# Silu as one activation, full 128-row transposes, 128-token dt weights and new step lists in an eight-core vision tower

## The chip, the cores and the metric

The kernel runs on the 8 cores of one Trainium2 chip. Each core works on its own part of the batch, with no exchange between cores. The metric is device time in microseconds (us) of the slowest core.

## What is computed

128 images of 224 x 224 are cut into 196 patches of 768 values. One layer follows, in float32:

```python
h = patches @ W.T + b + pos                       # 192 channels
x = layernorm(h); xn = layernorm(x) * ln_w + ln_b
z, xBC, dt = split(xn @ in_proj_w)                # 384, 384 + 64 + 64, 6
xBC = silu(causal_conv1d(xBC, conv_w, conv_b))    # 4 taps; gives x, B, C
dt = softplus(dt + dt_bias); A = -exp(A_log)      # 6 heads of 64 channels, 64 states
y = selective_scan(x, dt, A, B, C) + x * D
y = y * silu(z); y = y * rsqrt(mean(y*y) + eps) * rms_w
y = (y @ out_proj_w) * sigmoid(xn @ gate_w + gate_b)
h = h + x + y @ out_w + out_b
x = layernorm(h)
h = h + shared(x) + sum_e combine[e] * routed_e(x)  # top 2 of 3 by sigmoid(x @ router_w)
# every expert: (silu(x @ gw) * (x @ uw)) @ dw, inner width 384
```

## The kernel before

Each core has 16 images, in 8 groups of 2 images, that is 392 tokens. Tokens are handled as three full tiles of 128 and a rest of 8; the rests of the 8 groups make one more tile of 64 rows, which is projected piece by piece (`FULL`, `MAIN`, `RESTS`). Float32 products are made of float16 high and low parts with several matmuls each.

A group passes three stages. FRONT: embedding (`embed0`, `embed1`), norms (`norm1`, `xn1`), transposes of the rows (`ta`, `tb`), projections into z (`z0` to `z2`), x (`x0` to `x2`), B and C (`bc`), gate (`ga`, `gb`) and `dt`, softplus in twelve small steps (`soft0` to `soft11`), convolution (`conv0` to `conv3`), `silu0` to `silu3`, the z products `sz0` to `sz2`, cumulated decays (`cum`, `cpart`). BACK: the scan (`g`, `cb0` to `cb5`, `w0` to `w5`, `xt0` to `xt3`, `y0` to `y2`), output projections (`oa`, `ob`, `gate`, `ow0`, `ow1`), second norm, transposes `t2a`, `t2b`, and `route`. LATE: the experts. A step `f0` to `f12` is one of 12 inner tiles (4 experts x 3 tiles of 128; `f12` only finishes tile 11): TensorE makes gate and up products (10 matmuls), ScalarE `ft = tanh(gate / 2)`, VectorE `ft = (ft + 1) * gate` (L1263), and in step `h` VectorE `fh = ft * up` (L1273); ScalarE and GpSimd split `fh` into `fh_hi` and `fh_lo`; the steps `d` are the down products.

The order of all this is written out by hand: `PROLOGUE` for the start, then turns t = 3 to 7 that walk `ORDER` with LATE of group t - 2, BACK of t - 1 and FRONT of t, then `EPILOGUE`. Each engine walks the same list and takes from it what it has to do, in that order (`walk`). Engines wait for each other by semaphores. SyncE issues the transfers in list order too. Three PSUM banks (`mix`) are handed round in list order among the steps that need one; two more pairs are for gate and up.

Silu is made with Tanh: silu(v) = 0.5 v (tanh(v/2) + 1). For the convolution, ScalarE writes `convt` (L723) and VectorE the product into `xs` (L1074) or `bs` and `cs` (L1081). For z, ScalarE writes `zb` (L732) and `zt` (L735), VectorE the product `zs` (L1123). The factors 0.5 are folded into other constants.

In the prologue ScalarE, GpSimd and VectorE also split the weights: the projection weights (`wproj`), the output weights (`wout`), and eleven pieces of expert weights (`piece0` to `piece10`), which pass through the buffers `ft`, `fh` and `acc`. `bias` is a set of float32 matmuls on the raw projection weights. These raw weights lie in `zb` and `zt` until they are split.

The dt product uses the tokens as weights, 98 of them at a time (half an image; L1350 to L1354, a helper that `route` calls too). The row transposes are L1400 for the rest rows and L1403 for the full tiles.

Of the kernel before, what the change touches and what calls it, by code (L numbers as in the profile page):

```python
# [112 lines left out]
def turn(t, stages=(EARLY, FRONT, BACK, LATE)):  # L113
# [15 lines left out]
    w3@0 soft0@1 w4@0 cb4@0 soft1@1 cb5@0 w5@0 s0@0 x0@1 y1@0 soft2@1 y2@0 s1@0 x1@1 s2@0 soft3@1 x2@1 oa@0 soft4@1
    ob@0 conv0@1 conv1@1 gate@0 soft5@1 silu0@1 z0@1 glow@0 soft6@1 ss@0 soft7@1 sz0@1 bc@1 silu1@1 ow0@0 ow1@0  # L130
    soft8@1 base@1 z1@1 conv2@1 z2@1 norm2@0 silu2@1 embed0@2 ga@1 gb@1 soft9@1 xn2@0 soft10@1 conv3@1 embed1@2
    t2a@0 soft11@1 sz1@1 silu3@1 t2b@0 cum@1 g0@1 norm1@2 f0@0 cpart@1 route@0 xn1@2 g1@1 keep@0 xt1@1 xt3@1 sz2@1
    xt2@1 h0@0 w0@1 comb0@0 comb1@0 comb2@0 cb0@1 f1@0 h1@0 comb3@0 cb1@1 ta@2 f2@0 tb@2 h2@0 comb4@0 cb2@1 w1@1
    w2@1 f3@0 cb3@1 dt@2 h3@0 soft0@2 w3@1 comb5@0 split@3 soft1@2 f4@0 xt0@1 cb4@1 d00@0 h4@0 w4@1 x0@2 f5@0
    comb6@0 soft2@2 h5@0 y0@1 comb7@0 y1@1 comb8@0 cb5@1 w5@1 f6@0 z0@2 soft3@2 x1@2 y2@1 s0@1 s1@1 x2@2 store@0
    s2@1 z2@2 conv0@2 h6@0 soft4@2 comb9@0 d01@0 f7@0 bc@2 z1@2 conv1@2 oa@1 soft5@2 ob@1 conv2@2 keep@1 soft6@2
    d10@0 h7@0 f8@0 gate@1 glow@1 h8@0 soft7@2 d11@0 soft8@2 ss@1 f9@0 ow0@1 ow1@1 h9@0 norm2@1 f10@0 f11@0 h10@0
    xn2@1 soft9@2 h11@0 d20@0 sz0@2 soft10@2 soft11@2 sz1@2 ga@2 silu0@2 gb@2 d21@0 cum@2 f12@0 t2a@1 silu1@2 t2b@1
# [3 lines left out]
    xt0@7 xt3@7 f0@6 cb0@7 h0@6 f1@6 comb0@6 h1@6 g1@7 g0@7 f2@6 cb1@7 h2@6 xt1@7 w0@7 f3@6 comb1@6 comb2@6 h3@6
    f4@6 cb2@7 comb3@6 w1@7 xt2@7 h4@6 d00@6 comb4@6 w2@7 w3@7 cb3@7 cb4@7 y0@7 f5@6 cb5@7 s0@7 w4@7 h5@6 y1@7 d01@6
    w5@7 f6@6 y2@7 comb5@6 h6@6 s1@7 s2@7 f7@6 h7@6 f8@6 comb6@6 ob@7 comb7@6 comb8@6 h8@6 comb9@6 oa@7 gate@7
    glow@7 f9@6 d10@6 ss@7 ow0@7 ow1@7 norm2@7 h9@6 store@6 f10@6 xn2@7 h10@6 keep@7 d11@6 f11@6 t2a@7 t2b@7 h11@6
# [1586 lines left out]
```

## Time and profile before

| | us |
|---|---|
| median of 3 runs | 551.74 (551.11 to 553.5) |
| the profiled execution | 552.56 |
| its span on the slowest core, core 2 | 550.8 |
| spans of the eight cores | 544.7 to 550.8 |
| busy on core 2: TensorE, VectorE, ScalarE, GpSimd | 494.5, 452.1, 345.8, 270.5 |

All rows are of core 2. Times in a row are us from the start of the span, or us of busy time, and mean lengths of one instruction in ns. PE is TensorE, PEld its weight loads, DVE VectorE, ACT ScalarE, POOL GpSimd. PEclk is the granted TensorE clock as a share of the full 2.4 GHz. Matmul lengths overlap: one matmul's length holds the next one's start, so the pace is read from the starts.

### The profile page before, as it was taken

Reading aid. Unit: us, or ns where it says so; the run is one execution under the profiler, and the core shown is the slowest. Engines: PE = TensorE matmul, PEld = TensorE weight load, DVE = VectorE, ACT = ScalarE, POOL = GpSimd, SP = SyncE. Lnnn points to the kernel's source line nnn. Section 1 sums busy time; section 2 is a strip of 40 time slices with the busy share of each in tenths; the row PEclk is TensorE's granted clock in tenths of the full one; section 3 lists DMA queues with packets and bytes.
Section 4 is the critical chain, followed back from the end, with each engine's and each line's share of the span. In section 5 each row is a group of like instructions: output and inputs, shape, how many; then the busy total and the mean of one; then the engine's idle time right before and its main releaser. Section 6 shows DMA issues by size and latency. Waiting matters only on the chain. (4 is left out here: it accounts for less than half of the span.)

```text
span 550.8 us, 12044 instructions; the slowest of 8 cores (544.7 to 550.8 us)
## 1 busy us (share of the span) xinstructions
PE 494.5 (90%) x4272; PEld 359.9 (65%) x4272; DVE 452.1 (82%) x1142; ACT 345.8 (63%) x801; POOL 270.5 (49%) x262
## 2 busy tenths in 40 slices
PE   0857568979999999999999999999999999998995
PEld 0754345756668766777677667866786676765664
DVE  2536788887999989998999899989989999966663
ACT  2027676768855876677766876688566857744331
POOL 8366446414933665256723773275423642562331
PEclk9995887899999999999999999999999999999999
DMA  8662302000000300030003000300010001000100
GB/s 215 211 200 59 116 1 87 23 1 1 1 2 23 109 1 2 2 129 2 1 2 129 2 3 1 130 2 1 1 45 2 2 1 43 3 2 0 52 2 26
DMA packets 7484, 22.52 MB, mean 41 GB/s; under 512 B 960, under 2 KB 1280, under 8 KB 7424
## 3 DMA queue, kind: packets, MB, share of 16 engines
q1 hardware_dynamic: 7424, 21.75, 12.1%
q8 instruction: 35, 0.57, 0.5%
q14 instruction: 25, 0.20, 0.1%
HBM read 16.88 MB, written 2.41 MB: 35 GB/s over the span
## 5 line engine op out<-in xcount | busy, mean ns | idle before, releaser
L602 POOL TENSOR_TENSOR fh_lo<-fh,fh_hi 128x384 f16<-128x384 f32 (+1 forms) x96 | 93.7, 980 | 91.2 <-ACT fh_hi L811 90.7
L1635 PE MATMUL down<-down_hi,fh_hi 128*128 128x192 f16 (+1 forms) x300 | 74.2, 247 | 4.9 <-DVE acc L1287 2.6
L1637 PE MATMUL down<-down_hi,fh_lo 128*128 128x192 f16 (+1 forms) x300 | 73.8, 246 | 0.0
L1636 PE MATMUL down<-down_lo,fh_hi 128*128 128x192 f16 (+1 forms) x300 | 73.8, 246 | 0.0
L1054 DVE SCALAR_TENSOR_TENSOR conv<-xpad,cols,conv 128x392 f32<-128x392 f32 x96 | 69.5, 725 | 4.7 <-ACT conv L679 2.4
L1263 DVE SCALAR_TENSOR_TENSOR ft<-ft,gate 128x384 f32<-128x384 f32 (+1 forms) x96 | 53.4, 557 | 20.2 <-ACT ft L804 19.9
L804 ACT ACTIVATE ft<-gate 128x384 f32<-128x384 f32 (+1 forms) x96 | 47.3, 493 | 32.7 <-PE gate L1619 32.1
L811 ACT ACTIVATE fh_hi<-fh 128x384 f16<-128x384 f32 (+1 forms) x96 | 50.6, 527 | 16.8 <-DVE fh L1273 16.6
L1273 DVE TENSOR_TENSOR fh<-ft,up 128x384 f32<-128x384 f32 (+1 forms) x96 | 53.3, 556 | 0.9
L780 ACT ACTIVATE decay<-mix,ncum 98x196 f32<-98x196 f32 x96 | 41.0, 427 | 16.2 <-PE mix L1498 15.5
L1115 DVE SCALAR_TENSOR_TENSOR wgt<-decay,gm 98x588 f32<-98x588 f32 x48 | 41.4, 876 | 5.0 <-ACT decay L781 4.2
L569 POOL TENSOR_TENSOR y<-y,zs 128x392 f32<-128x392 f32 x24 | 26.0, 1096 | 31.3 <-DVE y L1135 28.4
L1635 PEld LDWEIGHTS down<-down_hi,fh_hi 128*128 128x128 f16 (+1 forms) x300 | 29.5, 98 | 14.4 <-DVE acc L1287 7.9
L530 POOL TENSOR_TENSOR pat_lo<-patches,pat_hi 128x1152 f16<-128x1152 f32 x15 | 35.7, 2397 | 6.0 <-ACT pat_hi L628 5.3
L1287 DVE SCALAR_TENSOR_TENSOR acc<-down,comb,acc 128x192 f32<-128x192 f32 (+1 forms) x75 | 28.5, 410 | 10.7 <-PE down L1637 10.5
L551 POOL TENSOR_TENSOR base<-base,rowc 128x576 f32<-128x576 f32 (+1 forms) x8 | 12.1, 1510 | 49.5 <-ACT base L696 49.5
L723 ACT ACTIVATE convt<-conv 128x392 f32<-128x392 f32 x32 | 16.9, 528 | 28.3 <-DVE conv L1054 28.3
L781 ACT ACTIVATE decay<-mix,ncum 98x98 f32<-98x98 f32 x96 | 33.5, 349 | 0.0
L1615 PE MATMUL gate<-fa_hi,wga_hi 128*128 128x384 f16 (+1 forms) x96 | 32.0, 333 | 1.6 <-DVE fh L1273 1.6
L1619 PE MATMUL gate<-fb_gate,wgub_lo 128*128 128x384 f16 (+1 forms) x96 | 31.8, 331 | 0.0
L1615 PE MATMUL up<-fa_hi,wua_hi 128*128 128x384 f16 (+1 forms) x96 | 31.8, 331 | 0.0
L1616 PE MATMUL up<-fa_hi,wua_lo 128*128 128x384 f16 (+1 forms) x96 | 31.8, 331 | 0.0
(293 smaller groups left out, 1611.8 us busy)
## 6 DMA issues: line engine op xcount, KB each, us to landing
patches<-in_patches SPq DMA_DIRECT2D x16, 576.0 KB, 6.3
...
```

Of the source, the lines that this page charges most:

```text
L602: gp.tensor_tensor(fh_lo[:, e % 2, k, c], fh[:, (t - 1) % 2, c], fh_hi[:, e % 2, k, c], ALU.subtract).then_inc(flo_ready.sem, 1)
L780: A(decay[:, h % 2, s, 0:TOKENS], ps[0:H, t0:t0 + TOKENS], ACT.Exp, bias=ncum[:, 2 * s, h:h + 1])
L804: A(ft[:, t % 2, c], gate_ps[t % 2][:, c], ACT.Tanh, scale=0.5).then_inc(ft_ready.sem, 1)
L811: A(fh_hi[:, e % 2, k, c], fh[:, (t - 1) % 2, c], ACT.Copy).then_inc(fhi_ready.sem, 1)
L1054: ins = V.scalar_tensor_tensor(out, xpad[:, k, :, tap:tap + TOKENS], col["conv_w"][:, TAPS * k + tap:TAPS * k + tap + 1], out, ALU.mult, A ...
L1115: V.scalar_tensor_tensor(wgt[:, h, :, :].rearrange("p s n -> p (s n)"), decay[:, h % 2, :, :].rearrange("p s n -> p (s n)"), 1.0, gm[:, :, ...
L1263: V.scalar_tensor_tensor(ft[:, t % 2, c], ft[:, t % 2, c], 1.0, gate_ps[t % 2][:, c], ALU.add, ALU.mult).then_inc(fg_ready.sem, 1)
L1273: V.tensor_tensor(fh[:, t % 2, c], ft[:, t % 2, c], up_ps[t % 2][:, c], ALU.mult).then_inc(fh_ready.sem, 1)
L1615: M(out[w], gua_hi[w][:, cols], fa_hi[:, c], start=True, stop=False, skip_group_check=True)
L1635: M(out, hi, down_hi[:, w], start=(k == 0), stop=False, skip_group_check=True)
L1636: M(out, hi, down_lo[:, w], start=False, stop=False, skip_group_check=True)
L1637: ins = M(out, lo, down_hi[:, w], start=False, stop=(k == NF - 1), skip_group_check=True)
```

## The change

- z: one Silu activation from PSUM to `zs` instead of Identity, Tanh and a VectorE product. `sz` steps are gone.
- Convolution: Silu from `conv` straight to `xs`, or in two half-height activations to `bs` and `cs`. `convt` and the `silu` steps are gone.
- Experts: gate tiles 5 to 11 use one Silu and no VectorE product; tiles 0 to 4 keep Tanh and the product. (There are 12 gate tiles; the thirteenth step has none.)
- Constants take up the factors of 2; in `soft10` an addition becomes one instruction that multiplies and adds.
- Row transposes take whole 128 x 128 blocks, the rest tile too; dt uses 128 tokens as weights, of which 98 count. Tails of the buffers are zeroed for this.
- The raw projection weights get memory of their own.
- `ORDER`, `PROLOGUE` and `EPILOGUE` are written anew.

```diff
 ORDER = """
-    comb0 embed0 embed1 cb0 norm1 f0 cb1 h0 xt0 f1 h1 xn1 comb1 g0 g1 w0 w1 f2 cb2 h2 w2 f3 comb2 xt2 xt3 split xt1
-    h3 f4 cb3 comb3 d00 h4 f5 ta w3 tb y0 h5 w4 cb4 f6 w5 cb5 x0 dt comb4 d01 soft0 store z0 conv0 y1 y2 soft1 comb5
-    s0 s1 soft2 h6 comb6 comb7 sz0 comb8 x1 s2 f7 soft3 h7 soft4 comb9 z1 f8 x2 oa conv1 ob gate soft5 h8 f9 silu0
-    d10 glow soft6 ss bc soft7 h9 d11 soft8 soft9 conv2 ow0 ow1 soft10 f10 z2 norm2 soft11 h10 f11 xn2 h11 d20 cum
-    f12 ga d21 silu1 t2a sz1 t2b d30 silu2 cpart gb route conv3 sz2 base d31 silu3 keep
+    embed0 embed1 norm1 cb0 f0 cb1 xt2 h0 f1 xn1 h1 g1 g0 comb0 store w0 w1 f2 h2 cb2 w2 f3 xt3 xt1 split xt0 h3 f4
+    ta comb1 tb cb3 h4 comb2 w3 f5 d00 dt y0 comb3 y1 h5 soft0 comb4 w4 soft1 cb4 w5 soft2 cb5 s0 soft3 d01 f6 x0 z1
+    comb5 comb6 comb7 soft4 y2 s1 s2 h6 soft5 f7 x1 comb8 x2 keep f8 conv0 oa h7 soft6 conv1 f9 comb9 h8 h9 gate d10
+    ob gb glow bc soft7 ss conv2 d11 ow0 ow1 soft8 f10 norm2 f11 h10 xn2 f12 h11 d20 ga soft9 soft10 z2 soft11 d21
+    cum t2a t2b d30 z0 cpart base conv3 route d31
 """.split()
...
 PROLOGUE = """
-    wproj@0 piece0@0 bias@0 piece1@0 embed0@0 embed1@0 piece2@0 piece3@0 piece4@0 norm1@0 piece5@0 xn1@0 ta@0 wout@0
-    piece6@0 tb@0 dt@0 split@1 x0@0 soft0@0 soft1@0 z0@0 piece7@0 soft2@0 x1@0 piece8@0 soft3@0 conv0@0 soft4@0
...
+    piece0@0 wproj@0 embed0@0 piece1@0 piece2@0 piece3@0 embed1@0 norm1@0 bias@0 xn1@0 piece4@0 ta@0 piece5@0 wout@0
+    piece6@0 tb@0 split@1 dt@0 soft0@0 x0@0 x1@0 soft1@0 z1@0 soft2@0 soft3@0 z2@0 gb@0 conv0@0 soft4@0 x2@0 conv1@0
+    piece7@0 soft5@0 bc@0 soft6@0 soft7@0 conv2@0 piece8@0 base@0 soft8@0 soft9@0 z0@0 conv3@0 soft10@0 soft11@0
+    embed0@1 embed1@1 cum@0 piece9@0 split@2 piece10@0 xt1@0 xt3@0 cpart@0 cb0@0 ga@0 norm1@1 g0@0 cb1@0 g1@0 xn1@1
...
 """.split()
...
+TANH_TILES = (0, 1, 2, 3, 4)
...
+        w1_raw = sb("w1_raw", [128, 2 * W1_COLS])
+        w1a_raw, w1b_raw = w1_raw[:, 0:W1_COLS], w1_raw[:, W1_COLS:2 * W1_COLS]
...
+            def silu_conv(g, k):
...
+                    A(xs[:, k, :].rearrange("p (s t) -> p s t", s=SEQS), conv[:, k, :, :], ACT.Silu).then_inc(silu_ready.sem, 1)
+                    return
...
+                for n, dst in enumerate((bs, cs)):
+                    ins = A(dst[0:STATE, :].rearrange("p (s t) -> p s t", s=SEQS), conv[n * STATE:(n + 1) * STATE, k, :, :], ACT.Silu)
+                ins.then_inc(silu_ready.sem, 1)
...
             def project_z(g, k):
...
-                A(zb[:, k, :], mix(u, g)[:, 0:T], ACT.Identity, bias=pbias[:, n:n + 1],
-                  scale=1.0 / WSCALE).then_inc(act_front.mark(), 1)
-                act.wait_ge(act_front.sem, act_front.now())
-                A(zt[:, k, :], zb[:, k, :], ACT.Tanh, scale=0.5).then_inc(emptied.sem(u, g), 1)
+                A(zs[:, k, :], mix(u, g)[:, 0:T], ACT.Silu, bias=pbias[:, n:n + 1],
+                  scale=1.0 / WSCALE).then_inc(emptied.sem(u, g), 1)
...
-                    A(ft[:, t % 2, c], gate_ps[t % 2][:, c], ACT.Tanh, scale=0.5).then_inc(ft_ready.sem, 1)
+                    if t in TANH_TILES:
+                        A(ft[:, t % 2, c], gate_ps[t % 2][:, c], ACT.Tanh, scale=0.5).then_inc(ft_ready.sem, 1)
+                    else:
+                        A(ft[:, t % 2, c], gate_ps[t % 2][:, c], ACT.Silu).then_inc(ft_ready.sem, 1)
...
-                        nc.tensor.transpose(mix(u, g)[0:width, t:t + RESTS], src[0:RESTS, FULL, c:c + width], ident[0:RESTS, 0:RESTS])
+                        nc.tensor.transpose(mix(u, g)[:, t:t + 128], flat[:, FULL * MODEL + c:FULL * MODEL + c + 128], ident[:, :])
...
-                        ins = nc.tensor.transpose(mix(u, g)[0:width, j * 128:j * 128 + m], src[0:m, j, c:c + width],
+                        ins = nc.tensor.transpose(mix(u, g)[:, j * 128:j * 128 + m], flat[0:m, j * MODEL + c:j * MODEL + c + 128],
                                                   ident[0:m, 0:m])
...
-                    t = slice(j * H, (j + 1) * H)
-                    ins = five_rows(mix(u, g)[0:H, j * HEADS:(j + 1) * HEADS],
+                    t = slice(j * H, j * H + 128)
+                    ins = five_rows(mix(u, g)[:, j * HEADS:(j + 1) * HEADS],
```

Steps in which ScalarE now uses Silu: `z`, `conv`, and `f5` to `f11`. Steps in which it uses Exp, before and after: `bias`, `soft0`, `cb0` to `cb5`, `route`. All other functions of ScalarE are Tanh, Copy, Identity and Square.

In the lists not shown the last Exp step of group 1 before `f5@0` is `cb4@1`, and `route@1` is the first after `f6@0`. In `EPILOGUE`, `f5@6` follows `cb5@7`, then come `route@7` and `f5@7`.

## Rows read from the trace of the kernel before

**Rows 1.** Page, part 1: busy us (share of the span) xinstructions by engine.

```profile
PE 494.5 (90%) x4272; PEld 359.9 (65%) x4272; DVE 452.1 (82%) x1142; ACT 345.8 (63%) x801; POOL 270.5 (49%) x262
```

**Rows 2.** Stretches: length, busy us (instructions) by engine, PEclk, DMA, GB/s.

```profile
0.00:45.00 45.00, 21.03 (x123) 19.27 (x124) 20.19 (x43) 11.16 (x17) 26.99 (x37) 0.94 0.64 193
45.00:165.00 120.00, 100.97 (x793) 68.89 (x792) 99.27 (x240) 85.04 (x190) 61.96 (x47) 0.87 0.10 33
165.00:452.00 287.00, 283.45 (x2595) 209.18 (x2594) 264.97 (x691) 203.72 (x487) 142.52 (x139) 1.00 0.08 28
452.00:551.00 99.00, 89.04 (x767) 62.60 (x765) 67.70 (x173) 45.84 (x110) 39.02 (x40) 1.00 0.05 18
```

**Rows 3.** The same view of two consecutive turns.

```profile
226.87:284.24 57.37, 56.72 (x521) 41.89 (x520) 52.64 (x138) 41.32 (x99) 29.30 (x29) 1.00 0.09 32
284.24:341.61 57.37, 56.72 (x521) 41.89 (x520) 52.65 (x138) 41.31 (x99) 29.30 (x29) 1.00 0.10 32
```

**Rows 4.** Waits of PE: us in total, times, longest us.

```profile
PE gate L1332 <- DMA zt<-in_w: 16.4, 1, 16.4
PE mix L1400 <- ACT rows L705: 8.0, 2, 7.5
PE mix L1341 <- ACT zt L735: 6.0, 1, 6.0
```

**Rows 5.** Timeline of PE, prologue: start us, us, what, [idle before].

```profile
16.43 0.56 PE L1332 MATMUL gate<-cols,zb 128*128 128x1 f32 x2 [16.43 <-DMA zt<-in_w]
26.24 0.49 PE L1336 MATMUL gate<-zt,cols 64*98 64x6 f32 x2
26.66 0.34 PE L1370 MATMUL mix<-tok_hi,pat_hi 128*128 128x192 f16 x1
43.31 0.36 PE L1400 MATMUL mix<-ident,rows 64*128 64x64 f32 x1 [7.54 <-ACT rows L705]
```

**Rows 6.** Timeline of VectorE in the prologue.

```profile
12.47 3.30 DVE L864 TENSOR_TENSOR pat_lo<-patches,pat_hi 128x1152 f16<-128x1152 f32 x1 [3.68 <-ACT pat_hi L628]
20.87 0.21 DVE L885 CAST identb<-ident 128x128 bf16<-128x128 f32 x1
```

**Rows 7.** Timeline of PE: transposes, dt and route.

```profile
284.24 0.85 PE L1403 MATMUL mix<-ident,rows 128*128 128x128 f32 x6
308.08 0.27 PE L1400 MATMUL mix<-ident,rows 64*128 64x64 f32 x1
309.38 0.55 PE L1513 MATMUL mix<-wgt,xdt 98*64 98x196 f32 x4
313.36 0.17 PE L1350 MATMUL mix<-w1a_hi,xa_hi 128*98 128x6 f16 x1
314.22 0.19 PE L1354 MATMUL mix<-w1b_lo,xb_hl 128*98 128x6 f16 x1
344.90 0.16 PE L1350 MATMUL mix<-ra_hi,fa_hi 128*128 128x3 f16 x1
345.25 0.16 PE L1354 MATMUL mix<-rb_lo,fb_hl 128*128 128x3 f16 x1
```

**Rows 8.** Lines of VectorE: xcount | busy us, mean ns | idle before.

```profile
L1074 DVE SCALAR_TENSOR_TENSOR xs<-convt,conv 128x392 f32<-128x392 f32 x24 | 18.4, 765 | 0.2 <-ACT convt L723 0.2
L1123 DVE SCALAR_TENSOR_TENSOR zs<-zt,zb 128x392 f32<-128x392 f32 x24 | 14.8, 615 | 0.2 <-ACT zt L735 0.2
L1263 DVE SCALAR_TENSOR_TENSOR ft<-ft,gate 128x384 f32<-128x384 f32 x84 | 45.9, 547 | 12.9 <-ACT ft L804 12.7
```

**Rows 9.** ScalarE by line and shape, the same columns.

```profile
L723 ACT ACTIVATE convt<-conv 128x392 f32<-128x392 f32 x32 | 16.9, 528 | 28.3 <-DVE conv L1054 28.3
L732 ACT ACTIVATE zb<-mix,pbias 128x392 f32<-128x392 f32 x24 | 13.9, 579 | 5.2 <-PE mix L1345 5.1
```

**Rows 10.** Timeline of ScalarE from the start.

```profile
0.79 1.28 ACT L628 ACT_TABLE_LOAD   x1 [0.79 <-PEq L1717]
8.31 1.16 ACT L628 ACTIVATE pat_hi<-patches 128x1152 f16<-128x1152 f32 x1 [6.24 <-DMA patches<-in_patches]
```

More of the change, by code:

```diff
@@ L104, in stage_of @@
     return FRONT
-OTHER_STEPS = ("s", "glow", "norm", "soft", "conv", "silu", "w", "gate", "split", "store", "base", "sz", "xn", "keep")
+OTHER_STEPS = ("s", "glow", "norm", "soft", "conv", "w", "gate", "split", "store", "base", "xn", "keep")
 MIX_BANKS = 3
@@ L129 @@
[L129 to L138, printed above, removed]
@@ new lines @@
+    xt2@0 w0@0 xt0@0 keep@0 w1@0 cb2@0 w2@0 ta@1 tb@1 y0@0 cb3@0 dt@1 cb4@0 w3@0 soft0@1 cb5@0 w4@0 s0@0 soft1@1
+    soft2@1 x0@1 w5@0 y1@0 soft3@1 z0@1 y2@0 s1@0 z2@1 s2@0 x1@1 conv0@1 z1@1 oa@0 soft4@1 conv1@1 soft5@1 gate@0
+    ob@0 x2@1 bc@1 soft6@1 soft7@1 soft8@1 glow@0 soft9@1 ss@0 conv2@1 base@1 soft10@1 ow0@0 ow1@0 ga@1 soft11@1
+    conv3@1 gb@1 norm2@0 embed0@2 xt3@1 xn2@0 cum@1 embed1@2 cpart@1 t2a@0 t2b@0 norm1@2 g0@1 cb0@1 g1@1 f0@0 xt0@1
+    w0@1 cb1@1 route@0 xn1@2 xt2@1 comb0@0 xt1@1 cb2@1 w1@1 comb1@0 h0@0 f1@0 y0@1 ta@2 h1@0 tb@2 f2@0 w2@1 h2@0
@@ new lines @@
+    store@0 w3@1 comb2@0 cb3@1 dt@2 f3@0 s0@1 h3@0 x0@2 soft0@2 soft1@2 cb5@1 comb3@0 y1@1 comb4@0 f4@0 cb4@1
+    soft2@2 h4@0 comb5@0 w4@1 w5@1 soft3@2 f5@0 s1@1 comb6@0 d00@0 comb7@0 x1@2 soft4@2 h5@0 y2@1 s2@1 f6@0 x2@2
+    soft5@2 keep@1 conv0@2 z1@2 soft6@2 d01@0 f7@0 oa@1 soft7@2 ob@1 f8@0 h6@0 soft8@2 conv1@2 h7@0 gate@1 comb8@0
+    comb9@0 bc@2 h8@0 glow@1 ss@1 d10@0 split@3 ow0@1 d11@0 ow1@1 soft9@2 f9@0 h9@0 f10@0 gb@2 norm2@1 h10@0
+    soft10@2 z2@2 f11@0 xn2@1 h11@0 soft11@2 d20@0 cum@2 f12@0 t2a@1 d21@0 t2b@1 base@2 z0@2 d30@0 cpart@2 conv2@2
@@ L140 @@
+    ga@2 conv3@2 route@1 d31@0
 """.split()
 EPILOGUE = """
[L142 to L145, printed above, removed]
@@ L146 @@
-    d20@6 route@7 f0@7 comb0@7 f12@6 h0@7 d21@6 comb1@7 f1@7 d30@6 h1@7 f2@7 store@7 d31@6 h2@7 f3@7 h3@7 f4@7 h4@7
-    f5@7 h5@7 d00@7 f6@7 comb2@7 comb3@7 comb4@7 d01@7 comb5@7 h6@7 comb6@7 f7@7 f8@7 h7@7 comb7@7 comb8@7 comb9@7
-    h8@7 d10@7 f9@7 d11@7 h9@7 f10@7 d20@7 h10@7 f11@7 h11@7 d21@7 d30@7 d31@7 f12@7
+    xt2@7 xt3@7 xt0@7 f0@6 h0@6 cb0@7 g1@7 f1@6 g0@7 h1@6 store@6 w0@7 w1@7 cb1@7 comb0@6 comb1@6 f2@6 h2@6 comb2@6
+    keep@7 w2@7 comb3@6 cb2@7 cb3@7 xt1@7 comb4@6 f3@6 comb5@6 h3@6 cb4@7 w3@7 comb6@6 f4@6 cb5@7 w4@7 h4@6 comb7@6
@@ new lines @@
+    y0@7 w5@7 f5@6 d00@6 y1@7 y2@7 s0@7 s1@7 d01@6 f6@6 h5@6 s2@7 h6@6 f7@6 f8@6 oa@7 h7@6 comb8@6 gate@7 ob@7 h8@6
+    comb9@6 glow@7 d10@6 ss@7 ow0@7 ow1@7 norm2@7 f9@6 f10@6 h9@6 xn2@7 d11@6 f11@6 h10@6 d20@6 h11@6 t2a@7 t2b@7
+    f12@6 d21@6 f0@7 route@7 d30@6 h0@7 f1@7 h1@7 comb0@7 f2@7 comb1@7 h2@7 d31@6 comb2@7 f3@7 h3@7 comb3@7 comb4@7
+    f4@7 comb5@7 f5@7 comb6@7 h4@7 comb7@7 comb8@7 d00@7 h5@7 f6@7 comb9@7 d01@7 f7@7 h6@7 d10@7 f8@7 h7@7 d11@7
+    f9@7 h8@7 h9@7 f10@7 h10@7 d20@7 f11@7 h11@7 d21@7 store@7 d30@7 d31@7 f12@7
@@ L281, in build @@
         base = sb("base", [128, TILES, MODEL])
[L282 to L283 removed]
+        rows1_all, rows2_all = sb("rows", [128, TILES * MODEL + KB]), sb("rows2", [128, TILES * MODEL + KB])
+        rows1, rows2 = (x[:, 0:TILES * MODEL].rearrange("p (j n) -> p j n", j=TILES) for x in (rows1_all, rows2_all))
         stats, small = sb("stats", [128, TILES, 6]), sb("small", [128, 6, TILES])
@@ L491, in _ @@
             gp = nc.gpsimd
-            fills = ((ident, 0.0), (upper, 1.0), (causal, 0.25), (ones, 1.0), (power, -0.5), (pick, 0.0), (cpt, 0.0),
+            fills = ((ident, 0.0), (upper, 1.0), (causal, 1.0), (ones, 1.0), (power, -0.5), (pick, 0.0), (cpt, 0.0),
                      (xpad, 0.0))
@@ L516, in _ @@
             gp.memset(fb_up[0:KB, :], 0.0).then_inc(s_const, 1)
+            pool.wait_ge(s_const, CONSTS - 3)
+            for tail in (xa_hi[:, T:T_WIDE], xa_lo[:, T:T_WIDE], xb_hl[:, T:T_WIDE]):
+                gp.memset(tail, 0.0).then_inc(s_const, 1)
             pool.wait_ge(s_const, CONSTS)
@@ L1311, in _ @@
                 steps[f"y{n}"] = lambda g, n=n: y_out(g, n)
-                steps[f"sz{n}"] = lambda g, n=n: gate_z(g, n)
-            for t in range(FTILES + 1):
+            for t in TANH_TILES:
                 steps[f"f{t}"] = lambda g, t=t: expert_gate(g, t)
```

121 lines of the change are left out of this document (48 added, 73 removed).

## The prediction

> **What bounds the kernel now.** I read the busy shares first, then the span cut into stretches, then two single turns, then the waits and the timeline of the prologue. TensorE is busy 494.5 us of 550.8 and VectorE 452.1; ScalarE has 345.8 [rows 1]. The shares hide stages with different limits, so I cut the span at 45, 165 and 452 us [rows 2]. From 165 to 452 us TensorE is busy 283.45 of 287 us at the full clock. Two consecutive stretches of 57.37 us hold the same 521 matmuls and the same 138 VectorE instructions [rows 3]: this is the turn, and the 287 us are five of them. In a turn TensorE is idle 0.65 us, VectorE 4.7 us, ScalarE 16.1 us. So TensorE sets the turn, with VectorE close behind, and what shortens VectorE alone can give back little there. Before 165 us it is different: TensorE is idle 24.0 us up to 45 and 19.0 us from 45 to 165, and the clock there is 0.87 on average [rows 2]. The three long waits of TensorE are all in the prologue [rows 4]: 16.4 us for the projection weights, 7.5 us for the normalised rows, 6.0 us for a z step of ScalarE. After 452 us it is idle 10.0 us.
>
> **The sum goes against the profiled execution's 552.56 us**, which is 0.8 us above the median of the runs, 551.74.
>
> **1. dt with 128-column weights.** The 20 matmuls of a group's dt have 98-column weights: from 313.36 to 314.22 lie 19 steps, 45 ns each. route is the same form with 128 columns: 14 steps from 344.90 to 345.25, 25 ns each [rows 7]. Twenty steps save 0.40 us a group, 3.2 us over eight. Bounds: 0 and 5 (in the prologue the steps run at the half clock).
>
> **2. Full-block transposes.** Rows of tile 3 are transposed as a 64-row block with a different shape than its neighbours. The eight transposes of a ta/tb step take 309.38 - 308.08 = 1.30 us. The six of t2a, all on 128 rows, take 0.85 us of which the last one's own length is 0.27: 0.116 us a step [rows 7]. Eight such steps are 0.93 us, so 0.37 us a group, 3.0 us over eight. Half of the blocks in t2a have 64 weight columns and the other half 128, and they keep the same pace, so the wider output costs nothing. The Trainium skill (TensorE: Matmul & The Clock Gate, "Weight-path perf modes — Fast Weight Load (FWL) and DoubleRow") says that weights load fast when there are 128 of them and the type is not FP32. The dt weights are f16 and fit; the transposes are f32, so by that rule alone this item would give 0 and the sum would be 3.0 us smaller. The row of the 64-row block is what I go by.
>
> **3. The bias products move behind the embedding.** Now they hold TensorE from 16.43 to 26.66 us, 10.2 us, before the first embedding matmul [rows 5]. What that matmul needs is there earlier: VectorE ends the low half of the patches at 15.8 us [rows 6]. The embedding then takes until 43.31 - 7.54 = 35.8 us, 9.1 us, and TensorE idles 7.54 us for the rows of xn1. In the new list embed0, embed1 and norm1 stand ahead of bias, so the bias products fill that idle time: embedding from 13.9 (its first 12 matmuls need only the high half) to 23.0, bias to 33.2, then some 3 us for VectorE's small bias steps and four row activations of some 0.55 us (estimate from [rows 9]), transposes at 36 us. That is 7 us. I take 6.6, because VectorE's split of the output weights still has to come between. The weight splits of VectorE (done at 21.1 us [rows 6]) stay ahead of its embedding additions and end before they are needed. Bounds: 2, if GpSimd's four weight pieces now ahead of norm1 make its power late, and 10.2. That the raw weights get their own memory changes no wait on this path.
>
> **4. VectorE's relief.** A group loses three xs products (765 ns), the two half-height ones of bc (priced as the 547 ns ones), three z products (615 ns) and seven of twelve ft products (547 ns; the code has 12 gate tiles, and tiles 5 to 11 change): 2.30 + 1.09 + 1.85 + 3.83 = 9.1 us [rows 8]. The softplus scaling moves within instructions and costs nothing. In a turn this leaves VectorE 43.6 of 57. TensorE can only take the idle 0.65 us and small gaps inside what the view counts as busy (after route's last step of 25 ns, say). I take 0.7 us a turn, 3.5 us for five; bounds 0 and 2 us a turn. In 45 to 165 us VectorE loses the front work of two groups and the experts of one, 2 x 5.2 + 3.8 = 14 us out of 99, where TensorE is idle 19.0 us: I take 5 us. After 452 us, 10.0 us of idle: 1.5 us, of which the last tile's missing product is 0.6.
>
> **5. ScalarE's side.** It loses three z copies a group (579 ns [rows 9]) and gains half an activation pair for bc (528 ns). The question is Silu's table. The trace has one table load, 1.28 us, for Exp, Tanh, Copy, Identity and Square together [rows 10]; no row shows where Silu lies. If it doesn't lie with Exp, a load falls at each change between them in ScalarE's order. Walking the new lists I count 29: six in the prologue (z1@0, cb0@0, z0@1, cb0@1, f5@0, route@1), four in each of five turns (f5, soft0, f6, route), three in the epilogue. 29 x 1.28 = 37 us; per turn 5.1. ScalarE then has 41.3 - 1.7 + 0.5 + 5.1 = 45.2 of 57 us: it stays behind TensorE. The one load of the trace ran 6 us ahead of its activation, which was still waiting for data [rows 10], so I expect many to run in ScalarE's waits. Queued behind the load at f5 are ft of tile 5 and fh_hi of tile 4; behind soft0's, the decays of heads 4 and 5; behind f6's, x0 and z1, whose banks TensorE wants back. TensorE has other work listed between: ahead of f8, the first to wait for tile 6, stand the up products of f6, x0, z1, y2 and all of f7. I charge 1 us, in the prologue, where cb0 is on the path of the first scan; bounds 0 and 37.
>
> The Trainium skill (ScalarE: Activation LUTs, "What ACT_TABLE_LOAD costs") gives 1283 ns for the load, as the row has it, and 1380 ns more of drain, 2.66 us a switch: 77 us for 29, or 10.6 a turn. ScalarE would have 51 of 57 us, and the charge would be nearer 2 to 3 us.
>
> **Sum:** 3.2 + 3.0 + 6.6 + 3.5 + (5 - 1) + 1.5 = 21.8 us. 552.6 - 21.8 = 530.8, against the median 530.
>
> **Rivals.**
> A. *Forecast, 530 us (its own range 521 to 538), chance 0.58.*
> B. *TensorE paces everything, VectorE's relief gives nothing.* Only items 1 to 3 count: 552.6 - 12.8 = 539.8, 539. For it: TensorE's 0.65 us of idle a turn. Against: the prologue's idle time. 0.20.
> C. *Table loads stand on the path.* Each load that delays a gate tile or a decay is passed on to TensorE, 1.28 us a piece. With all 29 and items 1 to 3 it ends at 552.6 - 12.8 + 37.2 = 577; with 20 exposed at 565. It decides (slower than before) from 10 exposed loads on if VectorE's relief gives nothing, from 17 on if it does. For it: four loads a turn where VectorE already waited for ft (12.9 us over the span [rows 8]). Against: 16 us of idle ScalarE a turn. 0.14. With the skill's 2.66 us, 5 to 8 exposed loads would be enough.
> D. *Silu lies with Exp and Tanh, no further load.* Then 529, in A's range; 0.03.
> E. *The new order of the lists costs what the items give:* a mix bank is handed on late in each turn, 2 to 3 us. 548 to 553; 0.05.
>
> **Chances.** The measurement tells 0.5% (2.8 us) from no change. Faster: A, B and D, less a little: 0.80. Same: E: 0.05. Slower: C and the rest: 0.15. The range reaches from A's lower end over B: 519 to 549; it leaves out C, most of E and a bit below.
>
> **What the profile after would show.** The turn, 57.37 us, should be 56.6 by items 1 and 2 and 55.9 with the relief; dt steps 25 ns, ta/tb 0.93 us. The first transposes start near 36 us instead of 43.3. VectorE's busy time falls by 70 us, ScalarE's rises by 28 us with 30 table loads of 1.28 us. If C holds, the turn is above 57.4 and TensorE waits for fh or mix banks behind ft or decay. The prediction is wrong if the turn lengthens, or if the first transposes don't come earlier because GpSimd's power is late.

## The result, and the profile after

The changed kernel takes 525.55 us (median of 4 runs, 523.92 to 526.82), the kernel before 551.49 us beside it. The ratio is 0.952, 95% interval 0.949 to 0.956: 26 us less. The forecast was 530, 519 to 549. In five executions of the variants below (573 to 611 us) cores of one die had a lower granted clock than the rest, and these are left out of all medians and ratios.

The page's busy shares, which answer to [rows 1]:

```profile
PE 477.1 (91%) x4272; PEld 357.6 (68%) x4272; DVE 415.8 (80%) x1022; ACT 376.9 (72%) x814; POOL 274.7 (53%) x267
```

VectorE has 120 instructions fewer but only 36 us less work, where 70 were forecast. ScalarE has 31 us more.

The span in stretches, against [rows 2] (length, busy us and instructions by engine, granted clock, DMA share, GB/s), then one turn of the same kernel, against [rows 3] (the next one is the same within 0.01 us):

```profile
0.00:36.00 36.00, 19.34 (x124) 17.34 (x124) 19.47 (x44) 11.32 (x17) 24.96 (x41) 0.89 0.74 216
36.00:152.00 116.00, 97.34 (x833) 69.34 (x834) 98.70 (x227) 90.25 (x194) 64.50 (x53) 0.89 0.14 42
152.00:431.00 279.00, 276.60 (x2602) 211.44 (x2600) 244.21 (x618) 227.25 (x499) 150.30 (x139) 1.00 0.08 29
431.00:522.20 91.20, 83.79 (x719) 59.48 (x717) 53.37 (x137) 48.10 (x107) 34.98 (x36) 1.00 0.05 19
```

```profile
207.94:263.78 55.84, 55.24 (x520) 42.29 (x520) 49.06 (x124) 45.85 (x100) 31.00 (x28) 1.00 0.09 33
```

This turn is 1.53 us shorter than before, and TensorE's busy time in it 1.48. Not all five are like it: the first takes 57.2 us (57.3 before), the next three 55.8 or 55.2, the last 55.2 on every core. Full clock and a busy TensorE hold from 152 to 431 us, as they did from 165 to 452. To see where the 26 us come from, both kernels are cut at the same instruction, the first transpose of t2a, as medians over the eight cores: t2a of the second group starts at 148.7 us instead of 167.0, the five turns from there take 279.8 us instead of 286.7, and from t2a of the seventh group to the end it is 91.6 us instead of 94.0. So 18 us of the gain lie in the prologue, 7 in the turns, 2.4 at the end (27.6 in sum: medians over the cores of one execution of each, so they need not add up to the 26 of the slowest core).

The waits of TensorE, against [rows 4] (us in total, times, longest), and its timeline in the prologue, against [rows 5]:

```profile
PE mix L1358 <- ACT pat_hi L633: 11.9, 1, 11.9
PE mix L1445 <- DVE dta L1041: 5.3, 1, 5.3
PE mix L1390 <- ACT rows L710: 3.0, 1, 3.0
PE mix L1329 <- DVE gated L1132: 1.7, 4, 0.4
```

```profile
11.94 0.32 PE L1358 MATMUL mix<-tok_hi,pat_hi 128*128 128x192 f16 x1 [11.94 <-ACT pat_hi L633]
23.51 0.38 PE L1320 MATMUL gate<-cols,w_raw 128*128 128x1 f32 x2
30.27 0.49 PE L1324 MATMUL gate<-w_raw,cols 64*98 64x6 f32 x2
33.72 0.48 PE L1390 MATMUL mix<-ident,rows 128*128 128x128 f32 x1 [2.96 <-ACT rows L710]
```

TensorE starts 4.5 us earlier, with the embedding; the bias products run from 23.5 to 30.8 us; 3.0 us of waiting for the rows are left of 7.5; and the first transposes start at 33.7 instead of 43.3.

Transposes and dt, against [rows 7]:

```profile
172.15 0.29 PE L1390 MATMUL mix<-ident,rows 128*128 128x128 f32 x1
173.05 0.33 PE L1488 MATMUL mix<-cumpart,pick 96*98 96x392 bf16 x1
```

```profile
288.08 0.17 PE L1338 MATMUL mix<-w1a_hi,xa_hi 128*128 128x6 f16 x1
288.56 0.17 PE L1342 MATMUL mix<-w1b_lo,xb_hl 128*128 128x6 f16 x1
```

Eight transposes take 0.90 us (1.30 before), and 19 dt steps 0.48 us, 25 ns each (45 before).

ScalarE's table loads by the line they stand ahead of (count, busy us, mean ns, idle before):

```profile
L820 ACT ACT_TABLE_LOAD x13 | 16.7, 1283 | 0.2
L833 ACT ACT_TABLE_LOAD x7 | 9.0, 1283 | 0.1
L779 ACT ACT_TABLE_LOAD x5 | 6.4, 1283 | 0.1
L747 ACT ACT_TABLE_LOAD x2 | 2.6, 1283 | 0.0
L793 ACT ACT_TABLE_LOAD x2 | 2.6, 1283 | 0.0
L633 ACT ACT_TABLE_LOAD x1 | 1.3, 1283 | 0.8 <-PEq L1707 0.8
```

There are 30, 38.5 us: the one of before and the 29 counted, at the price expected. Two of them in ScalarE's timeline, and then the next pair of decays:

```profile
286.55 0.34 ACT L794 ACTIVATE decay<-mix,ncum 98x98 f32<-98x98 f32 x1
286.91 1.28 ACT L820 ACT_TABLE_LOAD   x1
288.21 0.49 ACT L820 ACTIVATE ft<-gate 128x384 f32<-128x384 f32 x1
```

```profile
289.13 1.28 ACT L779 ACT_TABLE_LOAD   x1
291.23 0.43 ACT L793 ACTIVATE decay<-mix,ncum 98x196 f32<-98x196 f32 x1 [0.58 <-PE mix L1488]
```

The first load starts 0.02 us after the activation ahead of it ends, and the next activation 0.02 us behind it: 1.32 us from activation to activation, and 1.31 to 1.34 us in all 29 switches. The 1.38 us of drain that the Trainium skill adds (ScalarE: Activation LUTs, "What ACT_TABLE_LOAD costs") do not show in these rows, and the rows decide. Behind both loads ScalarE still waits 0.58 us for TensorE before it can make the next decays: here the loads delay nothing.

### The profile page after: what moved, and what is told of

Same layout as the page of the kernel before. It is cut to its first block and busy times, and to the rows that moved or that the text cites. A ratio compares the mean times of both kernels' runs of the same rounds, so it can differ in the third digit from the quotient of the medians.

```text
span 522.2 us, 11905 instructions; the slowest of 8 cores (518.7 to 522.2 us)
## 1 busy us (share of the span) xinstructions
PE 477.1 (91%) x4272; PEld 357.6 (68%) x4272; DVE 415.8 (80%) x1022; ACT 376.9 (72%) x814; POOL 274.7 (53%) x267
## 5 line engine op out<-in xcount | busy, mean ns | idle before, releaser
L607 POOL TENSOR_TENSOR fh_lo<-fh,fh_hi 128x384 f16<-128x384 f32 (+1 forms) x96 | 95.2, 994 | 95.2 <-ACT fh_hi L827 95.0
L1071 DVE SCALAR_TENSOR_TENSOR conv<-xpad,cols,conv 128x392 f32<-128x392 f32 x96 | 76.5, 797 | 2.3
L820 ACT ACTIVATE ft<-gate 128x384 f32<-128x384 f32 (+1 forms) x56 | 27.5, 491 | 29.3 <-PE gate L1609 28.8
L1358 PE MATMUL mix<-tok_hi,pat_hi 128*128 128x192 f16 x144 | 28.3, 261 | 12.2 <-ACT pat_hi L633 11.9
L1106 DVE SCALAR_TENSOR_TENSOR wgt<-decay,gm 98x588 f32<-98x588 f32 x48 | 36.7, 777 | 0.3 <-ACT decay L794 0.3
L1263 DVE TENSOR_TENSOR fh<-ft,up 128x384 f32<-128x384 f32 (+1 forms) x56 | 30.8, 555 | 6.8 <-ACT ft L820 4.2
L579 POOL TENSOR_TENSOR y_lo<-y,y_hi 128x392 f16<-128x392 f32 x24 | 27.3, 1149 | 9.2 <-ACT y_hi L803 9.1
L1607 PE MATMUL up<-fa_lo,wua_hi 128*128 128x384 f16 (+1 forms) x96 | 31.6, 329 | 0.0
L1608 PE MATMUL up<-fb_hl,wub_hi 128*128 128x384 f16 (+1 forms) x96 | 31.6, 329 | 0.0
```

Source lines behind the costliest of these rows:

```text
L607: gp.tensor_tensor(fh_lo[:, e % 2, k, c], fh[:, (t - 1) % 2, c], fh_hi[:, e % 2, k, c], ALU.subtract).then_inc(flo_ready.sem, 1)
L1071: ins = V.scalar_tensor_tensor(out, xpad[:, k, :, tap:tap + TOKENS], col["conv_w"][:, TAPS * k + tap:TAPS * k + tap + 1], out, ALU.mult, A ...
L1106: V.scalar_tensor_tensor(wgt[:, h, :, :].rearrange("p s n -> p (s n)"), decay[:, h % 2, :, :].rearrange("p s n -> p (s n)"), 1.0, gm[:, :, ...
L1607: M(out[w], gua_hi[w][:, cols], fa_lo[:, c], start=False, stop=False, skip_group_check=True)
L1608: M(out[w], gub_hi[w][:, cols], fb_hl[:, c], start=False, stop=False, skip_group_check=True)
```

## The experiments

Each ratio is against the kernel before as timed beside that run (551.21 us, or 551.84 for old_lists_one_table, tanh_0_to_3, short_fh_lo and comb9_later). "Changed" is the changed kernel at 525.3 to 525.6. The last three columns are medians over the eight cores of the profiled execution, in us: the start of the second group's t2a, from there to the seventh group's (five turns), and from there to the end.

| run | us | ratio, 95% interval | to t2a | five turns | end |
|---|---|---|---|---|---|
| before | 551.5 | | 167.0 | 286.7 | 94.0 |
| changed | 525.55 | 0.949 to 0.956 | 148.7 | 279.8 | 91.6 |
| changed_again | 525.29 | 0.950 to 0.955 | 150.1 | 279.2 | 91.6 |
| no_silu_table | 526.35 | 0.953 to 0.956 | 149.0 | 279.7 | 91.5 |
| old_lists | 575.60 | 1.042 to 1.046 | 164.2 | 306.9 | 99.4 |
| old_lists_one_table | 541.28 | 0.980 to 0.983 | 164.5 | 279.3 | 94.5 |
| before_late_bias | 543.16 | 0.983 to 0.987 | 158.2 | 286.8 | 93.9 |
| bias_first | 533.11 | 0.964 to 0.969 | 156.0 | 279.2 | 91.5 |
| old_shapes | 529.71 | 0.960 to 0.962 | 154.1 | 281.2 | 91.5 |
| tanh_0_to_3 | 532.67 | 0.965 to 0.968 | 153.2 | 282.8 | 93.2 |
| tanh_0_to_5 | 530.99 | 0.962 to 0.964 | 154.2 | 280.2 | 91.5 |
| tanh_0_to_7 | 538.78 | 0.975 to 0.980 | 152.7 | 284.2 | 95.8 |
| short_fh_lo | 523.05 | 0.947 to 0.950 | 149.6 | 276.8 | 91.6 |
| comb9_later | 526.79 | 0.952 to 0.957 | 149.8 | 280.5 | 91.7 |

### Do the table loads cost anything?

The theory is item 5, loads in ScalarE's waits; the rival is C. First all loads were taken away:

```
-A(ft[:, t % 2, c], gate_ps[t % 2][:, c], ACT.Silu).then_inc(ft_ready.sem, 1)
+A(ft[:, t % 2, c], gate_ps[t % 2][:, c], ACT.Tanh).then_inc(ft_ready.sem, 1)
 (and so for xs, bs and cs, zs)
```

> The changed kernel with each Silu activation replaced by a Tanh activation of the same shape, so that ScalarE has one table load instead of 30 and everything else keeps its place. It leaves Silu itself out. Theory 1 (the loads run in waits of ScalarE, the prediction's item 5): 1 to 3 us faster than the changed kernel, so 522.5 to 524.5 against 525.6. Rival (the loads stand partly on TensorE's path): with a third of the 29 exposed, 29 x 1.28 / 3 = 12 us faster, 513; with all of them, 488.

It was not faster at all: 526.35, above the ranges of both theories, and its interval overlaps that of changed. All 29 loads together cost nothing that shows. In its turn ScalarE has 5.3 us less than in the rows of after, and the turn is 0.1 us shorter than that one:

```profile
210.38:266.10 55.72, 55.12 (x520) 42.27 (x520) 48.96 (x124) 40.59 (x96) 30.96 (x28) 1.00 0.10 34
```

Then the same code was put in the old order, with the loads and without:

```
-    embed0 embed1 norm1 cb0 f0 cb1 xt2 h0 f1 xn1 h1 g1 g0 comb0 store w0 w1 f2 h2 cb2 w2 f3 xt3 xt1 split xt0 h3 f4
+    comb0 embed0 embed1 cb0 norm1 f0 cb1 h0 xt0 f1 h1 xn1 comb1 g0 g1 w0 w1 f2 cb2 h2 w2 f3 comb2 xt2 xt3 split
 (and so on: turn, prologue and epilogue of before, without the steps that the new code lacks)
```

> The changed kernel's code (Silu, full-block transposes, 128-token dt weights) with the order lists of before, less the steps that the new code no longer has; by a walk of these lists ScalarE then has 55 switches of table instead of 29, and the bias products stand ahead of the embedding again. Theory 1 (the gain is in the operations, and the loads are hidden): the bias move is lost (7.6 us by the run with the bias ahead), the rest stays: 533 to 536. Rival (the lists carry the gain: at 55 switches, some 9 a turn, 11 us of loads, they get onto TensorE's path): 545 to 560.

> The kernel with the order lists of before and the changed code, each Silu activation replaced by a Tanh of the same shape: one table load instead of 56. It leaves Silu itself out. Theory 1 (in these lists the table loads are what stands on TensorE's path: turn 61.4 us against 55.8): the turn falls to 55 to 57 us and the kernel to 530 to 540 us, against 575.6 with the loads. Rival (the old lists don't fit the new work, loads or not): the turn stays above 60 us and the kernel above 565.

Old_lists is slower than either of its theories said, and the turn of old_lists_one_table falls as its theory 1 said, to 55.84 us (its time, 541.28, is just above the range). In the old lists the loads cost 575.60 - 541.28 = 34 us, 28 of them in the five turns. A turn of old_lists and one of old_lists_one_table, then TensorE's longest wait in the first and what ScalarE did meanwhile:

```profile
287.95:349.36 61.41, 57.43 (x523) 42.88 (x521) 46.19 (x123) 50.55 (x105) 29.06 (x29) 0.97 0.08 30
289.00:344.84 55.84, 55.41 (x521) 41.85 (x519) 47.34 (x125) 40.28 (x98) 29.33 (x28) 1.00 0.10 33
```

```profile
321.82 0.33 PE L1305 MATMUL mix<-xa_hi,w1a_hi 128*128 128x392 f16 x1 [2.87 <-ACT decay L770]
```

```profile
316.59 0.35 ACT L770 ACTIVATE decay<-mix,ncum 98x98 f32<-98x98 f32 x1
316.96 1.28 ACT L796 ACT_TABLE_LOAD   x1
318.25 0.49 ACT L796 ACTIVATE ft<-gate 128x384 f32<-128x384 f32 x1
318.64 0.51 ACT L803 ACTIVATE fh_hi<-fh 128x384 f16<-128x384 f32 x1
319.17 1.28 ACT L769 ACT_TABLE_LOAD   x1
320.46 0.42 ACT L769 ACTIVATE decay<-mix,ncum 98x196 f32<-98x196 f32 x1
```

Four of the turn's eight loads fall into 9 us, from 311.5 to 320.5, around two gate tiles between pairs of decays, and ScalarE waits for nobody meanwhile. The last two lie ahead of the decays whose bank TensorE wants for the z projection. TensorE waits 2.87 us, and its granted clock falls behind the wait:

```profile
318.00:324.00 6.00, 3.13 (x36) 2.19 (x34) 2.23 (x10) 5.91 (x12) 0.91 (x1) 0.94 0.02 4
324.00:330.00 6.00, 6.00 (x44) 3.94 (x41) 5.22 (x10) 3.74 (x8) 3.85 (x4) 0.77 0.00 0
```

Of the 5.6 us that the loads add to this turn, 3.5 are TensorE's idle time (3.98 against 0.43 us) and 2.0 are longer busy time at the lower clock. So rival C is what happens in the old order, and the new lists are what makes the loads free. Apart from that the lists gain nothing in the turn: without loads it is 55.84 us in the old order and 55.73 in the new one, and the first turn is even longer in the new one, 57.1 against 55.9. In the prologue and at the end the new lists are worth 15 and 3 us. Without them the new code's prologue is only 2.5 us shorter than before (164.5 against 167.0) and its end no shorter (94.5 against 94.0); 2.5 us is itself no more than prologues vary by (last run below).

### The bias products

The prologue's step, taken out of the change and put into the kernel before:

```
 bias_first:        -piece0@0 wproj@0 embed0@0 ... embed1@0 norm1@0 bias@0 xn1@0
                    +wproj@0 piece0@0 bias@0 piece1@0 embed0@0 ... embed1@0 norm1@0 xn1@0
 before_late_bias:  -wproj@0 piece0@0 bias@0 piece1@0 embed0@0 embed1@0 ... norm1@0 piece5@0 xn1@0
                    +piece0@0 wproj@0 embed0@0 piece1@0 ... embed1@0 norm1@0 bias@0 xn1@0
```

> The changed kernel with the bias products of layer 0 ahead of the embedding again, in TensorE's list of the prologue alone. Theory 1 (the move fills the time in which TensorE waits for the normalised rows, and nothing else gave the prologue's first gain): the first row transposes fall back from 33.7 to about 43.3 us and the kernel is 9 to 10 us slower than the changed one, 535. Rival (part of the 9.6 us came from the raw weights' own memory, from VectorE or from a faster start): the transposes start at 37 to 40 us and the kernel is 4 to 6 us slower, 531. Second rival (later waits in the prologue swallow it): 0 to 2 us slower, 526 to 528.

> The kernel before, with only its prologue list changed: bias of layer 0 behind the embedding and norm1 in place of ahead of it. Theory 1 (the move alone is worth the prologue's first idle time): the first row transposes at about 34 to 36 us and 7 to 9 us faster than before, 542 to 544. Rival (it only pays together with fewer VectorE instructions, since VectorE is the next to be late in the prologue): 0 to 4 us faster, 547 to 551.

The edits do a little more than these texts say. All engines walk the list, so not only TensorE's order changes. `bias_first` also swaps `wproj` and `piece0`, and `before_late_bias` also takes `piece4` and `piece5` from ahead of `xn1` to behind it, as the new list does.

Both say 8 us: 533.11 - 525.3 = 7.8 and 551.21 - 543.16 = 8.05. In the kernel before, the first transposes move from 42.6 to 33.1 us (medians over the cores), 9.5, and 8.8 of them are left at t2a: theory 1 of the second expectation. The first run lies between its theories: undoing the move in the changed kernel puts the transposes from 33.5 to 40.5, 7.0 us. The other 2.5 us belong to the rest of the new prologue list, which `bias_first` keeps. They don't come from the raw weights' own memory: `old_lists` has that too, and its first transposes start at 42.5, and the first bias product starts at 15.5 us both in before and in `bias_first` (medians). A part of them can be seen in the trace of before: ahead of the rows ScalarE has a weight piece there that waits 4.67 us for its transfer, and the rows start at 41.41 us, though VectorE's last input for them is ready at 40.68. With `piece5` behind `xn1` that delay is gone.

### The shapes

```
-nc.tensor.transpose(mix(u, g)[:, t:t + 128], flat[:, FULL * MODEL + c:FULL * MODEL + c + 128], ident[:, :])
+nc.tensor.transpose(mix(u, g)[0:width, t:t + RESTS], src[0:RESTS, FULL, c:c + width], ident[0:RESTS, 0:RESTS])
-t = slice(j * H, j * H + 128)
+t = slice(j * H, (j + 1) * H)
```

> The changed kernel with the old shapes of the dt weights (98 columns) and of the row transposes (a 64-row block with a smaller output). Theory 1 (items 1 and 2 are TensorE time on the path, 0.77 us a group): 6.2 us slower than the changed kernel, 531.8. Rival (with TensorE idle more often, the steps lie partly in its waits): 3 us or less slower, 528.5. Theory by the page's rule for FP32 weights: only dt counts, 3.2 us, 528.8.

4.2 to 4.4 us slower, between the theories. After the first, every turn of all eight cores is 56.00 us, only 0.16 above the long turns of changed and 0.83 above its short ones:

```profile
212.53:268.53 56.00, 55.83 (x521) 42.60 (x520) 46.89 (x124) 45.85 (x100) 31.38 (x28) 1.00 0.10 33
```

TensorE is idle 0.17 us here, against 0.60 in the long turn of changed: its busy time there is 0.59 us less, and 0.43 of that comes back as a wait. In the short turns the shapes give 0.83 us. The rest of the difference, 4 to 5.4 us on the cores' medians, lies in the prologue, where two groups at 0.77 us explain 1.5 to 2 and the clock (last run below) may explain the rest; no run parts the two.

### VectorE against table loads: how many tiles by Silu

```
-TANH_TILES = (0, 1, 2, 3, 4)
+TANH_TILES = (0, 1, 2, 3)              (tanh_0_to_3)
+TANH_TILES = (0, 1, 2, 3, 4, 5)        (tanh_0_to_5)
+TANH_TILES = tuple(range(8))           (tanh_0_to_7)
```

> The changed kernel with expert tile 5 by Tanh too, so tiles 0 to 5 by Tanh and 6 to 12 by Silu: the switches of table fall from 29 to 19, by two a turn, 12.8 us less of ScalarE, and VectorE gets one more product of 0.55 us a group. Theory 1 (loads hidden, VectorE not the bound): within 1 us of the changed kernel, 524.6 to 526.6. Rival (loads at tile 5 on the path): up to 10 x 1.28 = 12.8 us faster, 513 to 520. Second rival (VectorE is close to the path): 1 to 4 us slower.

> The changed kernel with expert tiles 0 to 7 by Tanh, 8 to 12 by Silu: three more VectorE products of 0.55 us a group, 1.6 us more VectorE a turn, ten table loads fewer. Theory 1 (in a turn VectorE has room, 49 of 56 us): the turn stays at 55.8 us, and the kernel at 526 to 531. Rival (VectorE's relief shortened the turn by the 0.7 us that items 1 and 2 leave over): the turn grows by 0.3 to 0.7 us and the kernel stands at 530 to 535.

> The changed kernel with only the expert tiles 0 to 3 by Tanh: one VectorE product of 0.55 us a group less, and by a walk of the lists 43 switches of table instead of 29, some two more a turn. Theory 1 (what tanh_0_to_5 and tanh_0_to_7 lost is VectorE's time, and loads are hidden): 1 to 3 us faster than the changed kernel, 522.5 to 524.5. Rival (a load beside tile 4, early in the turn, delays the decays that stand next to it): 3 to 14 us slower, 528 to 539.

All three are slower than changed, two by more than any theory of theirs said. With three more VectorE products a turn (1.6 us) the turn grows to 56.6 us, TensorE waits for fh (first row), and the end is 4 us longer: VectorE's relief does shorten the turn. (Loads are not what it loses by: it has 20 where changed has 30.) With one product fewer but six loads a turn instead of four, it is 56.5, the rival's case, and the wait goes through the decays: TensorE waits for VectorE's wgt (second row), and VectorE for ScalarE's decay, 0.9 us a turn (third).

```profile
PE gate L1605 <- DVE fh L1260: 3.5, 5, 0.8
```

```profile
PE mix L1503 <- DVE wgt L1106: 2.6, 4, 0.7
```

```profile
DVE wgt L1106 <- ACT decay L794: 2.7, 3, 0.9
```

Five tiles by Tanh is the best of the four settings in these lists. The 5.4 us of tanh_0_to_5 aren't in the turns (0.07 each) but ahead of them: TensorE waits 1.84 us for a product of GpSimd in the first group, on all eight cores, and the clock drops behind it. The two make up some 3.5 us; the rest is within what the prologue varies by (last run below).

```profile
142.28 0.83 PE L1539 MATMUL mix<-ones,y 128*128 128x1 f32 x6 [1.84 <-POOL y L587]
```

```profile
144.00:150.00 6.00, 6.00 (x49) 4.67 (x47) 4.30 (x8) 2.48 (x4) 5.35 (x3) 0.73 0.01 3
```

### Why VectorE's work fell by half of the forecast

The instructions that the change removes are gone at about the prices of [rows 8], but others got longer. Of the 9.1 us forecast for a turn 3.6 came. The lengths of all VectorE instructions of a turn, added up, are 60.2 us before and 55.4 after: 4.7 us less, so the others got some 4.4 us longer. The remaining 1.1 us are that lengths overlap: an instruction that goes takes less busy time with it than its length. The convolution's taps take 808 ns on average in turns of the changed kernel, where they took 683, which is 1.5 us a turn. Two operations of the softplus chain, of one line and size, in the changed kernel's timeline, and then GpSimd at the time of the first:

```profile
298.10 0.74 DVE L1032 SCALAR_TENSOR_TENSOR sp<-sp 98x24 f32<-98x24 f32 x1
```

```profile
302.91 0.17 DVE L1032 SCALAR_TENSOR_TENSOR sp<-sp 98x24 f32<-98x24 f32 x1
```

```profile
297.79 1.02 POOL L574 TENSOR_TENSOR y<-y,zs 128x392 f32<-128x392 f32 x1 [0.64 <-DVE y L1119]
```

The first one takes four times as long as the second, and ends at 298.84 us, when GpSimd's operation beside it ends (297.79 + 1.02 = 298.81). To test this, GpSimd was given less to do:

```
-c = slice(0, late_columns(g))
+c = slice(0, 64 if 0 < g < GROUPS - 1 else late_columns(g))      # fh_lo only
```

> The changed kernel with GpSimd's low halves of the hidden tiles computed for 64 of 384 columns in groups 1 to 6; the other columns keep what an earlier group left. It leaves out that part of the low halves. GpSimd loses some 9 us a turn. Theory 1 (VectorE's operations are lengthened while GpSimd works, which is why its busy time fell by half of the forecast): VectorE's busy time in a turn falls from 49.1 to 46 to 48 us with the same instructions, VectorE is no longer late for the x projection's bank, and the turn is 55.17 us in all cores, 1 to 4 us in sum. Rival (the durations have nothing to do with GpSimd): VectorE stays at 49.1 us a turn and the kernel at 524 to 526.

```profile
209.90:265.00 55.10, 54.93 (x522) 42.23 (x520) 45.33 (x124) 45.72 (x101) 23.85 (x28) 1.00 0.10 34
```

With 7.15 us of GpSimd's work gone from the turn (9 were expected), VectorE's same 124 instructions take 3.7 us less, TensorE's wait for `gated` is gone, and after the first each turn of all cores is 55.10 us. (The bank is wanted by the projection into B and C, not x as the expectation has it.) So VectorE's durations do hang on GpSimd. That this is what lengthened them from before to after is likely but not isolated: GpSimd's own work grew only from 29.3 to 31.0 us, so it must be where the two meet. The order of the list has a part in that: the same code in the old order has 47.34 us of VectorE in a turn (old_lists_one_table), in the new order 48.96 (no_silu_table). The rule of the Trainium skill (SBUF — State Buffer, "Who interferes with whom"), that a VectorE instruction with two SBUF inputs and a GpSimd instruction that reads SBUF shut each other out, agrees with the convolution (a tap reads xpad and conv, both in SBUF), 714 ns on average in this run against 808.

The same wait, attacked by order alone:

```
-conv1 f9 comb9 h8 h9 gate d10
+conv1 f9 h8 h9 gate comb9 d10
```

> The changed kernel with the last step of the routing weights (a VectorE operation of 1 us) behind the hidden tiles 8 and 9 and the gate step in the turn's list, in place of ahead of them. Theory 1 (in the changed kernel's long turns of 55.84 us TensorE waits 0.17 us for a hidden tile and 0.5 us for the bank that the gate step empties, because VectorE is 0.7 us late there): each turn is 55.17 us and the kernel 2 to 3 us faster than the changed one, 522.5 to 524. Rival (VectorE is late over the whole turn, so another step waits instead): no change, 525 to 526.

The rival holds (526.79 is 0.8 us above its range). Long turns became 56.00 us instead of 55.84; the wait for gated is gone, and those for the accumulation grew, from 1.7 us in six to:

```profile
PE down L1625 <- DVE acc L1277: 2.8, 10, 0.8
```

No complete version beat the changed kernel; short_fh_lo did, by some 2 us, but it leaves out part of the low halves.

### The same kernel again

> The changed kernel itself, word for word, on the chip on which the others of this batch run. Every theory expects 524 to 527. Its profile shows how far the granted clock of the prologue varies between two runs of one program: if it does not vary, the stretch from 72 to 150 us takes the same time again and the 0.84 to 0.86 of the three variants is of their own making; if it varies by chance, the second profile shows other stretches at half clock and another time for them.

525.29 us, but the prologue varies from core to core. Two cores of this run, one program, in the same stretch, first core 3 (span 518.5 us), then core 7 (521.3 us):

```profile
78.00:84.00 6.00, 4.15 (x33) 2.38 (x33) 5.30 (x8) 5.44 (x10) 5.34 (x5) 1.00 0.00 0
```

```profile
78.00:84.00 6.00, 6.00 (x47) 3.70 (x44) 2.77 (x6) 3.27 (x5) 3.19 (x3) 0.78 0.00 0
```

Their t2a starts at 147.7 and 151.8 us. So the granted clock of the prologue varies by chance, and a difference of 2 to 3 us between two kernels' prologues cannot be put down to their edits. From 66 to 110 us, time at 1.2 GHz (twice the clock's shortfall times the length) has a median of 17 us over the cores of before, 5 over those of changed, 10 over those of changed_again and 16 over those of old_shapes.

## Why the prediction was right, and where it was not

1. **dt:** 25 ns a step as said, 0.40 us a group.
2. **Transposes:** 0.90 us where 0.93 was forecast. The row was the better guide than the Trainium skill's rule for FP32 weights (TensorE: Matmul & The Clock Gate, "Weight-path perf modes — Fast Weight Load (FWL) and DoubleRow"): blocks on all 128 rows have FP32 weights too and are quicker than the 64-row ones were. But items 1 and 2 together were worth some 4.3 us (old_shapes), not 6.2. The step that failed is taking TensorE's saved time as saved span: a turn gains 0.83 us by the shapes only where VectorE is in time, and 0.16 in the long turns, where TensorE then waits for VectorE.
3. **Bias:** the mechanism held, the size was too small: 8 us in time against 6.6, and the first transposes at 33.7 instead of 36. The mis-sized term is the length of the moved products. They were taken at their old 10.2 us and took 7.3 on this core (8.0 as the median), because they had run at 1.2 GHz and now run mostly at 2.4 (last section); the wait of 3 us for the rows came out as estimated. In before_late_bias some of the 8 us is not the bias products but the weight pieces that moved with them. That the raw weights' own memory changes nothing held.
4. **VectorE's relief:** the relief of 9.1 us a turn came out as 3.6 (52.65 to 49.06). What failed is the assumption that the rest of VectorE's work keeps its durations, and, for 1.1 us, adding up lengths that overlap. The turn came out nevertheless: 55.84 us, 55.9 forecast. That is in part luck, for the split was wrong: with the old shapes it is 56.00, so relief and order alone take 1.37 us off, twice the 0.7 charged, and the shapes add 0.16 to 0.83. The order has little part in it, for old_lists_one_table has 55.84 too, and tanh_0_to_7 takes 0.8 us away again. The short turns of 55.17 (the last one on all eight cores, others on some) don't have the wait of 0.42 us for `gated`, and the last one has less work for VectorE and GpSimd too (45.8 and 26.1 us). Neither they nor the first turn, which gained 0.1 us, were foreseen.
5. **Table loads:** number, price and cost (nothing that can be measured) as forecast. The reason given, that ScalarE has 16 us of idle time a turn, isn't enough: with the old lists ScalarE had idle time as well, and the loads cost 34 us. What decides is where they stand. In both orders two loads lie between two groups of decays. In the new one ScalarE waits for TensorE behind them anyway (0.58 us, in the rows above); in the old one four come in 9 us without a wait of ScalarE, and TensorE wants the bank behind the last. The prediction gave the lists no credit and had them only as a cost (rival E); they are worth 575.6 - 525.4 = 50 us to this code, 34 of them by hiding the loads.
6. **Where the missing 4.5 us came from, and what was luck:** the sum had 21.8 us and 26 came. The turns gave 7 us (7.4 in the sum) and the end 2.4 (2.3). The prologue gained 18 us where the sum had 12 (6.6, 5 - 1 and 1.5 for two groups of items 1 and 2). 2.2 to 2.9 of the 6 are the quicker bias products, and 7 to 12 us less at 1.2 GHz from 66 to 110 us are worth up to half as much, 3.5 to 6; the sum had no term for the clock. But the terms that it did have are not borne out one by one. It put the relief of VectorE at 5 us in the prologue and 1.5 at the end, and with the new code in the old order, without loads, the prologue gained 2.5 us for relief and shapes together and the end lost 0.5. It is the new list, put at nothing, that brings the rest: 15.5 us in the prologue, 7 of them the bias products, and 3 at the end. So the bias products were forecast by their mechanism, the turns by a sum whose parts were not right, and the rest by terms that were too large beside one, the list, that was left out: there the nearness of 530 to 525.5 is luck. How the other 8 us of the new prologue come about, no run shows.

Of the rivals, B (539) and D (no loads) are out for the changed kernel, C is true of the old lists only, and E did not show. The new code in the old order without loads takes 541.28 us, near B's figure.
